# Score banks in two pairs, one bank for all else, and small operations on GpSimd, in an attention and mixture-of-experts layer

**Profile.** The page is one execution under the profiler, slowest core; times in us unless marked ns, Lnnn a source line. Parts: engine busy times, 40 slices in busy tenths (PEclk is TensorE's granted clock), DMA queues, the critical chain, the costliest instruction groups (busy, mean ns, idle before and its releaser), DMA issues. The chain is left out here.

```text
span 750.6 us, 13424 instructions
## 1 busy us (share of the span) xinstructions
PE 613.2 (82%) x3892; PEld 263.4 (35%) x3892; DVE 616.1 (82%) x1110; ACT 391.0 (52%) x754; POOL 475.9 (63%) x446
## 2 busy tenths in 40 slices
PE   0435778998899889988999899989997977798697
PEld 0211233333433343434333433343333322232366
DVE  6639889979798889887997899799978999989511
ACT  1200455666467646763676467646764544466221
POOL 6244566959676967695869687868785786309000
PEclk9957799999999999998999999999998998999799
DMA  5445151146114601461135203520352013001011
GB/s 167 133 127 169 50 198 48 48 156 216 35 48 164 220 32 45 163 216 41 36 144 206 79 33 119 216 96 33 120 211 102 33 38 153 29 30 44 14 57 56
DMA packets 38516, 77.44 MB, mean 103 GB/s; under 512 B 3347, under 2 KB 22419, under 8 KB 38486
## 3 DMA queue, kind: packets, MB, share of 16 engines
q1 hardware_dynamic: 37110, 75.84, 28.8%
q10 hardware_dynamic: 1376, 1.23, 0.6%
HBM read 61.79 MB, written 14.75 MB: 102 GB/s over the span
## 5 line engine op out<-in xcount | busy, mean ns | idle before, releaser
L702 ACT ACTIVATE PT<-st_bank 128x512 f32<-128x512 f32 x512 | 295.8, 598 | 185.3 <-PE st_bank L474 175.2
L988 DVE TENSOR_REDUCE neg_max<-s_bank 128x1 f32<-128x512 f32 x384 | 256.6, 680 | 80.5 <-PE s_bank L461 80.1
L459 PE MATMUL s_bank<-K,Q 128*128 128x512 bf16 x384 | 153.7, 401 | 79.7 <-DVE neg_max L988 59.0
L472 PE MATMUL st_bank<-Q,K 128*128 128x512 bf16 x512 | 198.6, 389 | 4.5 <-ACT PT L702 3.8
L486 PE MATMUL pv_bank<-PT,vaug 128*9 128x512 f32 x1024 | 138.2, 613 | 1.1 <-ACT PT L702 0.9
L834 POOL TENSOR_TENSOR qk_prod<-k_near,nat 128x1152 f32<-128x1152 f32 x32 | 86.6, 2707 | 65.8 <-DVE near_qk L968 59.5
L459 PEld LDWEIGHTS s_bank<-K,Q 128*128 128x128 bf16 x384 | 37.7, 98 | 240.6 <-DVE neg_max L988 169.2
L474 PE MATMUL st_bank<-band_b,ident_b 128*128 128x136 bf16 (+1 forms) x512 | 115.1, 225 | 0.0
L874 POOL TENSOR_TENSOR v_near<-v_near,rest_data 128x1152 f32<-128x1152 f32 x32 | 78.8, 2495 | 49.6 <-DMA v_near<-v_rows 49.6
L859 POOL TENSOR_TENSOR pv_prod<-v_near,near_p 128x1152 f32<-128x1152 f32 x32 | 70.1, 2192 | 50.3 <-ACT near_p L729 47.9
L461 PE MATMUL s_bank<-band_b,ident_b 128*128 128x132 bf16 (+1 forms) x384 | 87.8, 229 | 0.0
(11 more groups left out here) (166 smaller groups left out, 869.0 us busy)
## 6 DMA issues: line engine op xcount, KB each, us to landing
k_near<-k_rows SPq DMA_DIRECT2D x16, 1152.0 KB, 6.7
v_near<-v_rows SPq DMA_DIRECT2D x8, 2304.0 KB, 8.0
Q<-q_parts_dram SPq DMA_DIRECT2D x32, 288.0 KB
K<-k_parts_dram SPq DMA_DIRECT2D x96, 96.0 KB
q_parts_dram<-q_parts SPq DMA_DIRECT2D x24, 128.0 KB, 4.5
k_parts_dram<-k_parts SPq DMA_DIRECT2D x24, 128.0 KB, 2.6
k_rows<-nat SPq DMA_DIRECT2D x8, 256.0 KB, 2.3
v_rows<-nat SPq DMA_DIRECT2D x8, 256.0 KB, 2.7
```

Source lines behind the costliest of these rows:

```text
L459: pe.matmul(bank[:, :], Q[:, q, g, n * P:(n + 1) * P], K[:, q, g, :], start=True, stop=True)
L472: pe.matmul(bank[:, :], K[:, q, g, n * P:(n + 1) * P], Q[:, q, g, :], start=True, stop=True)
L702: act.activation(PT[:, n, g, :], st_bank[u % 2][:, :], ACT.Exp).then_inc(S["exp_ready"], 1)
L988: dve.tensor_reduce(neg_max[:, q % 2, u // TB, u % TB:u % TB + 1], max_bank(q, u)[:, :], AX.X, ALU.max, negate=True)\
```

**Starting point.**

| | before |
|---|---|
| median of 3 runs | 754.84 us (753.87 to 755.05) |
| span of the profiled execution | 750.6 us |
| TensorE matmul busy | 613.2 us (82%) |
| VectorE busy | 616.1 us (82%) |
| ScalarE busy | 391.0 us (52%) |
| GpSimd busy | 475.9 us (63%) |
| mean granted TensorE clock | 0.941 |

**Reference program.**

```python
xn = _layernorm(x)
q = shape((xn @ Wq + bq) * SCALING); k = shape(xn @ Wk + bk); v = shape(xn @ Wv + bv)
attn_weights = einsum('btd,bsd->bts', q, k) + _rel_to_abs(einsum('btd,md->btm', q, rel_k[0]))
attn_probs = softmax(attn_weights)
attn_output = einsum('bts,bsd->btd', attn_probs, v) + einsum('btm,md->btd', _abs_to_rel(attn_probs), rel_v[0])
x = x + (attn_output @ Wo + bo) + _ffn(xn)     # _ffn: top 2 of 8 experts, each keeps 256 of 512 rows
```

**Patch.** The two score banks become two pairs of banks (`s_pair`); one reduce takes the maxima of two units. `m` alone replaces m0, m1 and m2, with waits that name the copy that frees it. The near terms are stored head by head with the nine offsets innermost, and their relative term is read by VectorE where TensorE left it. The minimum with the near terms and the first bf16 part are one reduce each on VectorE; the second part, c_used, the near subtraction and the end of the attention go to GpSimd. The start projects q and k ahead of the natural rows, and the DMA queue sends the packed parts ahead of the near rows.

```diff
-        s_bank = [... psum_tensor(f"s_bank{i}", [P, T], fp32) for i in range(2)]
+        s_pair = [... psum_tensor(f"s_pair{i}", [P, 2, T], fp32) for i in range(2)]
-        m0 = ...; m1 = ...; m2 = ...
+        m = ...
...
 # sync (DMA queue), each batch
+                pack(b, 3, line(b, units))
                 if not first:
                     load_v_near(b)
-                pack(b, 3, line(b, units))
                 if not last:
                     save_xnT(nxt)
+                    save_parts(nxt)
+                    pack(nxt, 0, line(b, units, UNITS))
                     save_kv(nxt)
                     load_k_near(nxt)
-                    save_parts(nxt)
-                    for q in range(QUADS - 1):
+                    for q in (1, 2):
                         pack(nxt, q, line(b, units, UNITS * (q + 1)))
...
 # tensor: s_unit
-                    four = (0, 1) < (q, u) < (2, 2)
-                    wait(pe, S["max_ready"], done - 3 if four else done - 1)
+                if u % 2 == 0:
+                    wait(pe, S["max_ready"], PAIRS * (QUADS * b + q) + u // 2 - 1)
-                bank = max_bank(q, u)
+                bank = s_pair[u // 2 % 2][:, u % 2, :]
...
 # tensor: the start
+            for n in range(2):
+                project_T(st_bank[n], n)
             pe.wait_ge(S["bias_ready"], 1)
             for n in range(TB):
-                project(0, n)
-            for n in range(2):
-                project_T(0, n)
+                project((m, s_pair[1][:, 0, :], s_pair[1][:, 1, :], s_pair[0][:, 0, :])[n], n)
...
 # tensor: between(b, q, u), what is laid between the units; all of it in m
+  (0, 1) transposes_xn   (0, 3) (0, 7) project_T   (0, 10) (0, 12) (0, 14) (1, 0) project   (2, 3) (2, 9) relative
+  u == 5 transpose_o     u == (9, 9, 7, 9)[q] transpose_c     (3, 7) transpose_attn   (3, 12) project_out
...
 # gpsimd
+            def second_part(b, q):
+                hs = slice(q * G, q * G + G)
+                pool.wait_ge(S["row_max_ready"], 2 * (QUADS * b + q + 1))
+                pool.tensor_tensor(c_parts[:, 1, :, :], neg_c[:, :, :], c_parts[:, 0, :, :], ALU.subtract).then_inc(S["c_ready"], 1)
+                pool.wait_ge(S["c_ready"], QUADS * b + q + 1)
+                pool.tensor_tensor(c_used[:, :, hs], c_parts[:, 0, ...], c_parts[:, 1, ...], ALU.add).then_inc(S["c_used_ready"], 1)
+            near_minus_max and the last two steps of finish_attention: as on VectorE before
+            order in a batch: second_part(b, 1), fill_vaug, split, add_emb_v(b, 0), split, finish_attention(b - 1),
+              add_emb_v(b, 1..3), second_part(b, 2), near_products(b + 1, 0..1), second_part(b, 3), near_minus_max,
+              near_products(b + 1, 2..3), fill_vaug twice, near_values(b, 0..1), second_part(b + 1, 0), near_values(b, 2..3), fill_vaug
-                for n in range(TB):
-                    ins = pool.tensor_tensor(vaug[:, q, n, :, 0:D], nat[:, n, c:c + G * D]..., one, ALU.mult)
+                pool.tensor_tensor(vaug[:, q, :, :, 0:D], nat[:, :, c:c + G * D]..., one, ALU.mult)
...
 # vector
-                dve.tensor_reduce(neg_max[:, q % 2, u // TB, u % TB:u % TB + 1], max_bank(q, u)[:, :], AX.X, ALU.max, negate=True)
+                dve.tensor_reduce(neg_limits[:, q, g, n:n + 2, 0], s_pair[k % 2][:, :, :], AX.X, ALU.max, negate=True)
...
+            def row_maximum(b, q):
+                ...
+                dve.tensor_reduce(neg_c[...], limits, AX.X, ALU.min).then_inc(S["row_max_ready"], 1)
+                wait(dve, S["cT_ps"], QUADS * b + q)
+                dve.tensor_reduce(c_parts[:, 0, ...], limits, AX.X, ALU.min).then_inc(S["row_max_ready"], 1)
...
-            NEAR_QK_AT = ((1, 10), (1, 12), (2, 6), (2, 8))
+            NEAR_QK_AT = ((1, 13), (2, 1), (2, 7), (2, 11))
```

More of the change, by code:

```diff
@@ L45 @@
 UNITS = G * TB
+PAIRS = UNITS // 2
 NPROJ = 3 * E + NEXP
@@ L354, in _ @@
             pack(zero, 0, 0)
-            load_k_near_half(zero, 1)
-            for q in (1, 2):
-                pack(zero, q, 0)
+            save_kv(zero)
+            pack(zero, 1, 0)
+            wait(sp, S["pads_written"], 64)
+            load_k_near(zero)
+            pack(zero, 2, 0)
             save_xnT(zero)
@@ L414, in project, with project_T, relative @@
                     .then_inc(S["nat_ps"], 1)
-            def project_T(b, n):
-                pe.wait_ge(S["nat_ready"], TB * b + 3 + n)
-                pe.matmul((m1, m2)[n][:, :], wcat[:, n * E:(n + 1) * E], xnT[:, :], start=True, stop=True)\
+            def project_T(bank, n):
+                pe.matmul(bank[:, :], wcat[:, n * E:(n + 1) * E], xnT[:, :], start=True, stop=True)\
                     .then_inc(S["qkT_ps"], 1)
[L422 to L433, removed]
+            def relative(bank, k):
+                for n in (2 * k, 2 * k + 1):
+                    at_edge = n in (0, TB - 1)
+                    cols = bank[:, (n - 2 * k) * JH:(n - 2 * k + 1) * JH]
+                    ins = pe.matmul(cols, qT[:, n * P:(n + 1) * P], ek_block[:, :, :].rearrange("p h j -> p (h j)"),
+                                    start=True, stop=not at_edge)
+                    if at_edge:
+                        ins = pe.matmul(cols.rearrange("p (h j) -> p h j", j=J), ident[:, :],
+                                        edge[:, n // (TB - 1), :].rearrange("p (j h) -> p h j", h=H), start=False, stop=True)
                 ins.then_inc(S["rel_ps"], 1)
@@ L492, in transpose_o @@
                 pe.wait_ge(S["pvT_ready"], QUADS * b + q + 1)
[L494 to L497, removed]
                 for n in range(TB):
-                    ins = pe.transpose(m0[:, n * P:(n + 1) * P], pvT[:, n * P:(n + 1) * P], ident[:, :])
+                    ins = pe.transpose(m[:, n * P:(n + 1) * P], pvT[:, n * P:(n + 1) * P], ident[:, :])
                 ins.then_inc(S["o_ps"], 1)
@@ L519, in project_out @@
                     cols = slice(n * P, (n + 1) * P)
-                    pe.matmul(m2[:, cols], oT[:, cols], wo[:, :], start=True, stop=False)
-                    ins = pe.matmul(m2[:, cols], ones_rows[:, :], brow_parts[:, NPROJ:NPROJ + E], start=False, stop=True)
+                    pe.matmul(bank[:, cols], oT[:, cols], wo[:, :], start=True, stop=False)
+                    ins = pe.matmul(bank[:, cols], ones_rows[:, :], brow_parts[:, NPROJ:NPROJ + E], start=False, stop=True)
                 ins.then_inc(S["wo_ps"], 1)
@@ L539, in _, with between @@
                     s_unit(0, q, u)
-                    if q == 1 and u == 1:
+                    if q == 1 and u == 3:
+                        pe.wait_ge(S["near_ready"], 2)
                         transpose_c(0, 0)
+            def between(b, q, u, last):
+                first = isinstance(b, int) and b == 0
+                cT_before = QUADS * b + q + 1
+                o_before = QUADS * b + q - 1
+                if not last:
+                    if (q, u) == (0, 1):
+                        pe.wait_ge(S["cT_ready"], cT_before)
+                        if not first:
+                            pe.wait_ge(S["x_res_ready"], b - 1)
+                        transposes_xn(b + 1)
+                    if (q, u) == (0, 3):
+                        pe.wait_ge(S["xnT_ready"], b + 2)
+                        project_T(m, 0)
+                    if (q, u) == (0, 7):
+                        pe.wait_ge(S["qkT_ready"], 2 * (b + 1) + 1)
+                        wait(pe, S["o_raw_ready"], QUADS * b)
+                        project_T(m, 1)
+                    if (q, u) == (0, 10):
+                        pe.wait_ge(S["cT_ready"], cT_before + 1)
+                        project(m, 0)
+                    if (q, u) in ((0, 12), (0, 14), (1, 0)):
+                        n = ((0, 12), (0, 14), (1, 0)).index((q, u)) + 1
+                        pe.wait_ge(S["nat_ready"], TB * (b + 1) + n)
+                        project(m, n)
+                    if (q, u) == (2, 3):
+                        if isinstance(b, int) and b == B - 2:
+                            pe.wait_ge(S["route_kept"], 1)
+                        else:
+                            pe.wait_ge(S["cT_ready"], cT_before)
+                        relative(m, 0)
+                    if (q, u) == (2, 9):
+                        pe.wait_ge(S["cT_ready"], cT_before + 1)
+                        relative(m, 1)
+                if u == 5:
+                    if q == 0 and not first:
+                        if last:
+                            pe.wait_ge(S["cT_ready"], cT_before)
+                            pe.wait_ge(S["x_res_ready"], b - 1)
+                        else:
+                            pe.wait_ge(S["qkT_ready"], 2 * (b + 1) + 1)
+                        transpose_o(b - 1, QUADS - 1)
+                    if q > 0:
+                        if q == 1 and not last:
+                            pe.wait_ge(S["nat_ready"], TB * (b + 2))
+                        elif q == 2 and not last:
```

(147 more changed lines are left out.)

361 lines of the change are left out of this document (141 added, 220 removed).

**Predicted.** It took TensorE, busy 69.7 of about 77 us per batch, to set the pace. From 754.8 us it took 29 for eight batches and 6 for the start, with the tail unchanged: 720 us, range 702 to 747.

**After the run.** Change in run time: +7.7%.

The change made the kernel slower: 812.10 us (811.15 to 812.52, four runs) against 754.94 us (753.87 to 755.53), a ratio of 1.077, 95% interval 1.0748 to 1.0797.

A forecast was written before the change was run, and what follows sets the result against it.

The forecast's parts named there:

- VectorE gives up much.: In each batch, pair reduces and work moved off VectorE cut its busy time from 67.3 to some 54 us.
- GpSimd goes to perhaps 65 us.: In each batch, GpSimd's load rises from 58.2 to perhaps 65 us, with small operations at about 245 ns.
- 4 of TensorE's 7.3 us of idle time are won, 73 us a batch.: In mid-program batches of about 77 us, 4 us of TensorE idle time go, about 29 us over eight.
- Sending their parts ahead of the near rows should win about 6 us: At the start, projecting q and k first and sending their parts before the near rows saves about 6 us.
- The tail stays.: At the end of the kernel, no change in time was expected.
- The way to slower: In batches, near keys behind packed parts delay VectorE and transposes: 3 us more per batch, about 773 us; slower 0.13.

**Why the prediction was wrong.**

The forecast was 720 us, and the kernel took 812.1, against 754.9 before. The main cause of the measured outcome is the order in which the changed kernel hands its transfers to the one DMA queue: with nothing but that order changed (near values ahead of the fourth pack, split parts saved as soon as they are made, then the natural rows, near keys and packs, and the start as before), the same banks, pairs and GpSimd work took 735.6 us, 0.977 of before (0.971 to 0.983), so the order costs 76 us and turns a gain of 2.3% into a loss of 7.7%. (A pack loads one quarter's Q and K from the saved split parts; the near keys and values are those of the band, loaded from the saved natural rows.) With the order of before put back instead it took 781.7 us, because the packed K was then what came late (TensorE stood 9.7 us for it in the batch looked at). The new order alone, put into the kernel before, took that from 753.3 to 935.0 us.

- **"VectorE gives up much."** It did: 509.7 us busy instead of 616.1, and 52.8 us in a middle stretch where 54 was forecast. The mechanism was right; the pair reduce was mis-sized, 1219 ns measured where 1160 was estimated, which saves 141 ns per pair instead of 200. The estimate's slope had been taken from two reduces that read different memories, PSUM and SBUF. The Trainium skill, "Perfetto Trace Analysis", section "Optimizing Scalar/DVE Operations", states some 125 ns of access per VectorE instruction on PSUM; the 141 ns saved by joining two is near it.
- **"GpSimd goes to perhaps 65 us."** It came to 60.4 in the 85 us stretch, as the small operations cost 222 to 229 ns each and the joined copy of the values 399 ns where four took 980. Its load was no trouble; what it had to wait for in its ordered queue was.
- **"4 of TensorE's 7.3 us of idle time are won, 73 us a batch."** This step failed: the mean batch took 84.9 us. It took the batch as a sum of engine loads, with TensorE's as the bound, and left out that one batch's transfers feed the next through GpSimd's ordered queue: near values, split of k, saved parts, pack, saved rows, near keys, near products, near values again. Behind other transfers in the queue, saved rows landed in 8.4 us instead of 2.7 and near values in 14.8 instead of 8.0, the near keys were asked for 42 us after the fourth pack instead of 17, and one turn of that loop became 84.9 us long where the batch had been 77.0. (Eight times 4 is 32 us, not the 29 that the forecast adds up; that changes nothing here.)
- **"Sending their parts ahead of the near rows should win about 6 us" in the start.** The first score did come at 39.9 instead of 49.5 us, but the near keys then landed only at 55.1, VectorE stood 15.7 us at the first near sum, and the first exponential came 7.4 us later than before. The step looked at the first score and not at what the first exponential also needs. With the start's order of before put back, in a kernel that already had the batches' old order, it came 7.0 us earlier, at 76.1.
- **"The tail stays."** It became 10.6 us shorter. Before, VectorE was still at the search for the experts' rows until 701.2 us, 9 us behind the last exponential, and TensorE waited 7.4 us for it; after the change the search is done 10 us ahead of the last exponential (752.7 of 762.9 us) and that wait is gone. That the lighter VectorE is the reason was not tried by itself.
- **The way to slower** that the forecast named was this mechanism: near keys behind the packed parts, VectorE standing at the near sums, and the half of c that GpSimd makes held up behind it. It was priced at 3 us a batch, and measured 7.9, because the near values behind the fourth pack were not in it: with that one load moved back the kernel took 772.6 us, 39.5 less, and a batch 80.0 us, 3.0 more than before. So the price fits the near keys alone, but the forecast gave no working for it, and that may be luck. It had a chance of 0.13; the diff's three moved lines deserved a walk through the queue before that.
- **GpSimd's share of c (the row maximum in its two bf16 parts) was not what cost the time.** TensorE stood 24.5 us for it in all. With its small operations back on VectorE that wait was 2.6 us, and the kernel took 828.3 us, 16 us more than with the whole change.
- **The lower clock is at most a part, and came back with the order.** TensorE's granted clock averaged 0.89 instead of 0.941, and its 3892 matmuls were busy 625.2 us instead of 613.2; with the queue's order mended it was 0.937. No run set the clock apart.

Even with the order mended, the gain is not the one forecast: eight batches, from first to last exponential, took 611.6 us against 615.9, so 0.5 us a batch where 4 was hoped for, and the end gives the larger part, 10.6 us. In the middle, from one load of the near values to the next, six batches took 75.6 us each against 76.7 before, so no more than 1.0 us a batch is won there either, with VectorE's lighter load in place. TensorE is busy for at least 68.5 us of one 75 us stretch; which waits keep it from the forecast's 73 was not tested. In the last batch TensorE stood once for 16.8 us for a copy out of the one bank m, with the search steps ahead of that copy in VectorE's queue; this was read from the trace only, and what the batches would take without it was not tried.

**What to carry to other kernels.**

When a change lightens an engine and also reorders the transfers that feed it, walk one whole turn of the loop along the transfers, from issue to landing to the first reader, before adding up engine loads: an engine that reads late data in an ordered queue passes the delay to all. In a shared queue, issue each transfer when its source is ready, and put the short save that unlocks a later load ahead of bulk packs. When an old order is put back, check that the sources still become ready in the old order; here the parts had overtaken the rows, and only a third order suited them.

**What the runs showed of the hardware that was not expected.**

A 256 KB save that lands in 2.7 us with little ahead of it took 8.4 us behind one pack (288 KB of Q and three times 96 KB of K) in the same queue, and a 2304 KB load went from 8.0 to 14.8 us behind another. The packs cost the queue far more than their bytes would suggest: in the start after the change the packed K landed 8 us after its last issue (31.8 to 39.9 us).

The trace shows where the time goes. The two saves of the natural rows end with 32 signals of landing, 16 each. In the kernel before all 32 had come 2.7 us after the second issue. In each of the changed kernel's eight batches 26 of them had come after 3.0 us at the latest, and only the last six came late, 7.2 to 9.2 us after it. One batch of the changed kernel: the first row below has the saves, issued at 445.20 and 445.72 us, the second the time in which the last two transfers of K were still under way and the DMA engines worked little (last three columns: granted clock, mean busy share of the 16 DMA engines, GB/s):

```profile
445.70:448.30 2.60, 0.09 (x1) 0.09 (x1) 2.36 (x6) 0.00 (x0) 2.52 (x3) 1.00 0.75 241
448.50:452.30 3.80, 3.80 (x18) 1.70 (x20) 1.23 (x1) 2.17 (x5) 0.00 (x0) 0.57 0.18 53
```

A share of 0.18 of 16 engines is some three engines at work, at 53 GB/s in all, and in both kernels each of the four large transfers of a pack ends with three signals close together (the last at 452.4 us here). So the packs ran on three of the 16 engines, and the saves behind one were held up by their pieces on those three while the others had passed. In the kernel's text each load of a pack reads its source three times over (a leading dimension of `PARTS`, 3, with step 0); that this is why three engines carry it is a guess, and a pack cut so that more engines share it was not tried. It would be the first thing to try next: it might make the order of the queue matter less.
